# The causal mask of two attention stages: from products on TensorE to a select on GpSimd

### Which function is being tuned?

```python
scores = jnp.einsum('bhqd,bhkd->bhqk', Q, K) * scale
causal = jnp.triu(jnp.ones((s, s), dtype=bool), k=1)
scores = jnp.where(causal[None, None], -jnp.inf, scores)
attn = jax.nn.softmax(scores, axis=-1)
out = jnp.einsum('bhqk,bhkd->bhqd', attn, V)
```

### Which lines change?

The mask products and the constant that they used go away, and every score product now starts its accumulation itself. On a diagonal step GpSimd selects on the exponentials, in place: in the 128x128 square on the diagonal, two heads to an instruction, what lies beyond the causal limit becomes 0. `weigh` waits for both selects of its step. GpSimd's issuing of the output copies (layer 1) moves into the same loop over the steps. The mask of the maximum products stays.

```diff
-                def masks(s):
-
-                    u, qb, j = steps[s]
-                    if j < TPB * qb:
-                        return
-                    if s > 0:
-                        pe.wait_ge(exp_done.sem, 2 * s)
-                    at = span(s).start
-                    for g in range(G):
-                        pe.matmul(k.ps[:, g, at:at + P], k.ident_b[:, :], k.maskT_b[:, :],
-                                  start=True, stop=False, skip_group_check=True)
-
...
-                                      qf[at:at + K_S, slot, cols], start=not diagonal, stop=not whole,
+                                      qf[at:at + K_S, slot, cols], start=True, stop=not whole,
...
                     pe.wait_ge(exp_done.sem, 2 * s + 2)
+                    if s in diagonal_steps:
+                        pe.wait_ge(cut.sem, 2 * diagonal_steps.index(s) + 2)
...
-                masks(0)
...
-                    if s + 1 < NS:
-                        masks(s + 1)
                 weigh(NS - 1)
...
             def _(pool):
-                finish.gpsimd(pool, o_raw, evacuated, NBLOCKS)
+                for s in range(NS):
+                    for pair in range(2 if s in diagonal_steps else 0):
+                        e = expT[:, s % 2, 2 * pair:2 * pair + 2, span(s).start:span(s).start + P]
+                        pool.wait_ge(exp_done.sem, 2 * s + pair + 1)
+                        pool.affine_select(out=e, in_=e, compare_op=ALU.is_ge, fill=0.0, base=0,
+                                           pattern=[[0, 2], [1, P]], channel_multiplier=-1).then_inc(cut.sem, 1)
+                    if s > 0 and s - 1 in last_step:
+                        finish.gpsimd(pool, last_step.index(s - 1), o_raw, evacuated)
+                finish.gpsimd(pool, NBLOCKS - 1, o_raw, evacuated)
+                finish.close(pool, NBLOCKS)
```

More of the change, by code:

```diff
@@ L120, in __init__ @@
         self.ident_b = sb("ident_b", [P, P], BF16)
-        self.mask_b, self.maskT_b = sb("mask_b", [P, P], BF16), sb("maskT_b", [P, P], BF16)
+        self.mask_b = sb("mask_b", [P, P], BF16)
         self.mean_w = sb("mean_w", [P, P])
@@ L265, in _ @@
             dve.memset(k.eps[:, :], EPS).then_inc(k.stored.sem, 1)
-            dve.wait_ge(k.const.sem, 6)
+            dve.wait_ge(k.const.sem, 4)
             dve.tensor_copy(k.ident_b[:, :], k.ident[:, :]).then_inc(k.const.sem, 1)
@@ L272, in _ @@
             pool.memset(k.mask_b[:, :], 0.0).then_inc(k.const.sem, 1)
-            pool.memset(k.maskT_b[:, :], 0.0).then_inc(k.const.sem, 1)
-            pool.wait_ge(k.const.sem, 3)
+            pool.wait_ge(k.const.sem, 2)
             pool.affine_select(out=k.ident[:, :], in_=k.ident[:, :], compare_op=ALU.not_equal, fill=1.0,
@@ L279, in _ @@
                                base=0, pattern=[[-1, P]], channel_multiplier=1).then_inc(k.const.sem, 1)
-            pool.affine_select(out=k.maskT_b[:, :], in_=k.maskT_b[:, :], compare_op=ALU.is_ge, fill=NEG,
-                               base=0, pattern=[[1, P]], channel_multiplier=-1).then_inc(k.const.sem, 1)
 def layer0(core):
@@ L740, in attention @@
         scored, exp_done, used = tally("scored"), tally("exp_done"), tally("used")
-        evacuated = tally("evacuated")
+        evacuated, cut = tally("evacuated"), tally("cut")
+        diagonal_steps = [s for s, (u, qb, j) in enumerate(steps) if j >= TPB * qb]
         M_OPS = 4 if whole else 1
@@ L887, in score @@
                     b, slot, keys, cols = NB * u + qb, (NB * u + qb) % SLOTS_B, quads[u].keys, span(s)
-                    diagonal = j >= TPB * qb
                     if s > 0:
@@ L1032, in wait_taken, with gpsimd, close @@
         eng.wait_ge(self.moved[b % 2].sem, 16 * 2 * HEADS_AT_ONCE * (b // 2 + 1))
[L1034 to L1043, removed]
+    def gpsimd(self, pool, b, o_raw, evacuated):
+        u, cols = b // NB, slice(b % NB * TB, (b % NB + 1) * TB)
+        pool.wait_ge(evacuated.sem, b + 1)
+        for g in range(HEADS_AT_ONCE):
+            at, to = 32 * g, 16 * (HEADS_AT_ONCE * u + g)
+            pool.dma_start(self.o_c[to:to + 16, 0, cols], o_raw[at:at + 16, b % 2, 0, :])\
+                .then_inc(self.moved[b % 2].sem, 16)
+            pool.dma_start(self.s_c[to:to + 16, cols], o_raw[at + 16:at + 32, b % 2, 0, :])\
+                .then_inc(self.moved[b % 2].sem, 16)
+    def close(self, pool, blocks):
         for n in range(2):
@@ L1079, in wait_taken, with gpsimd, close @@
         eng.wait_ge(self.taken.sem, b + 1)
-    def gpsimd(self, pool, o_raw, evacuated, blocks):
-        pool.wait_ge(evacuated.sem, blocks)
+    def gpsimd(self, pool, b, o_raw, evacuated):
+        pass
+    def close(self, pool, blocks):
+        pass
     def vector(self, dve, b, part, o_raw, evacuated):
```

### What does the profiler show before the change?

One profiled execution on the slowest core, in us unless ns is written; L12 is line 12 of the kernel. 1 busy time (PEld: TensorE's weight loads), 2 busy tenths in 40 slices (PEclk: granted clock), 3 DMA queues, 4 the chain that ended last, 5 costly groups with the idle time before them and its releaser, 6 DMA issues. The chain is left out here.

```text
span 4575.9 us, 51980 instructions
## 1 busy us (share of the span) xinstructions
PE 4068.7 (89%) x20024; PEld 1705.8 (37%) x20024; DVE 2065.5 (45%) x3969; ACT 1324.0 (29%) x1885; POOL 189.6 (4%) x274
## 2 busy tenths in 40 slices
PE   6668999899997997999998559996889999999998
PEld 2223444344443321444457424442223333333333
DVE  7785000121122772222212344444666666776661
ACT  6775000111110452111112111110334444444442
POOL 0000000000000100111100320000000000000000
PEclk8788999999998896999999769997999999999999
DMA  3014000200001202000059741212120210001000
GB/s 107 28 37 168 27 9 0 89 10 14 14 14 23 37 15 80 35 20 15 12 215 354 245 157 61 69 63 77 48 52 20 52 29 23 23 15 28 22 4 37
DMA packets 131193, 268.60 MB, mean 59 GB/s; under 512 B 19541, under 2 KB 62421, under 8 KB 128561
## 3 DMA queue, kind: packets, MB, share of 16 engines
q1 hardware_dynamic: 107312, 216.70, 14.9%
q0 software_dynamic: 12288, 28.21, 2.1%
q10 hardware_dynamic: 11392, 20.98, 1.2%
HBM read 182.11 MB, written 89.06 MB: 59 GB/s over the span
## 5 line engine op out<-in xcount | busy, mean ns | idle before, releaser
L975 DVE TENSOR_REDUCE part_max<-ps 128x1 f32<-128x512 f32 (+2 forms) x1600 | 898.1, 604 | 481.5 <-PE ps L868 475.1
L956 ACT ACTIVATE expT<-ps 128x1024 f32<-128x1024 f32 (+3 forms) x800 | 672.9, 893 | 968.8 <-PE ps L903 822.0
L868 PE MATMUL ps<-kst,qst 128*128 128x512 bf16 (+4 forms) x1600 | 482.0, 363 | 41.7 <-DVE part_max L975 39.4
L897 PE MATMUL ps<-qf,kf 32*128 32x512 f32 (+6 forms) x3200 | 423.1, 599 | 20.6 <-ACT expT L956 10.0
L235 PE MATMUL ps<-xn,wa 128*128 128x512 f32 x768 | 350.1, 617 | 81.3 <-issue 57.5
L235 PE MATMUL ps<-xn,wf 128*128 128x512 f32 x832 | 360.9, 595 | 10.7 <-DVE wf L1315 10.7
L235 PE MATMUL ps<-xn_in,wf 128*128 128x512 f32 (+1 forms) x704 | 306.2, 597 | 24.2 <-DMA xn_in<-xn_saved 21.5
L917 PE MATMUL ps<-expT,ones 128*32 128x512 f32 (+3 forms) x2560 | 293.3, 530 | 0.0
L386 ACT ACTIVATE cand<-bit,table,step 128x264 f32<-128x264 int32 x512 | 259.2, 594 | 58.9 <-DVE bit L421 58.9
L235 PEld LDWEIGHTS ps<-xn,wa 128*128 128x128 f32 x768 | 151.7, 199 | 278.7 <-issue 256.4
L868 PEld LDWEIGHTS ps<-kst,qst 128*128 128x128 bf16 (+1 forms) x1600 | 134.5, 99 | 304.5 <-DVE part_max L975 234.6
(11 more groups left out here) (240 smaller groups left out, 4143.8 us busy)
## 6 DMA issues: line engine op xcount, KB each, us to landing
w_exp<-in_L_we SPq DMA_DIRECT2D x64, 768.0 KB, 5.5
slots_x<-zero SPq DMA_DIRECT2D x4, 4096.0 KB, 29.2
xe<-slots_x SPq DMA_DIRECT2D x64, 256.0 KB, 7.4
slots_y<-ye ACTq DMA_DIRECT2D x64, 256.0 KB, 6.5
qst<-q_p SPq DMA_DIRECT2D x128, 128.0 KB, 3.1
q_p<-halves SPq DMA_DIRECT2D x36, 256.0 KB, 2.7
idx<-in_L_idx SPq DMA_DIRECT2D x68, 132.0 KB, 2.1
wf<-in_L_wq SPq DMA_DIRECT2D x3, 2816.0 KB, 17.4
```

The costliest lines, as they stand in the source:

```text
L868: pe.matmul(k.ps[:, bank, 0:width], qst[0:K_M, b % 2, g, i * P:(i + 1) * P], kst[0:K_M, keys, 0 if quads[u].shared else g, c * TB:c * TB + ...
L897: m = pe.matmul(k.ps[:, g, cols], kf[at:at + K_S, keys, j * P:(j + 1) * P], qf[at:at + K_S, slot, cols], start=not diagonal, stop=not whol ...
L956: act.activation(expT[:, s % 2, heads, span(s)], k.ps[:, heads, span(s)], ACT.Exp, scale=scale).then_inc(exp_done.sem, 1)
L975: dve.tensor_reduce(part_max[:, b % 2, TPB * g + i, c:c + 1], k.ps[:, bank, 0:width], X_AXIS, ALU.max).then_inc(max_emptied.sem, 1)
```

### What were the times without the change?

| | value |
|---|---|
| time, median of 3 runs | 4584.69 us (4583.07 to 4593.23) |
| profiled execution, own time / span | 4577.66 us / 4575.9 us |
| mean granted TensorE clock | 0.935 |
| TensorE (PE) busy, whole span | 4068.7 us, 89% |
| VectorE (DVE) busy | 2065.5 us, 45% |
| ScalarE (ACT) busy | 1324.0 us, 29% |
| GpSimd (POOL) busy | 189.6 us, 4% |
| 3390 to 3800 us (layer 3's attention): PE / DVE / ACT / POOL busy | 396.97 / 281.14 / 179.40 / 0.00 of 410 us |
| granted clock in that stretch | 1.00 |
| 1480 to 1600 us (layer 1's attention): PE / DVE / ACT / POOL busy | 111.73 / 94.65 / 47.64 / 11.73 of 120 us |
| granted clock in that stretch | 0.85 |

### What happened to the run time?

The kernel needs nearly the same time, 0.34% less.

The changed kernel takes 4566.23 us (median of 8 runs, 4559.34 to 4583.72) against 4583.59 us for the kernel before (8 runs, 4575.56 to 4593.23). The ratio is 0.9966, with a 95% interval of 0.9952 to 0.9980: faster by 17 us, or 0.34%. The profiled execution took 4569.29 us (span 4567.6 us, mean granted clock 0.933).

The account below looks back on a forecast made before the run. TensorE was taken to set the pace in the attention stages. Diagonal steps give back 35 us, less 6 us allowed for VectorE, with the selects off the path: 4556 us, range 4541 to 4574.

Parts of the forecast that it names:

- What a step gives back: Each diagonal attention step: 0.31 us of mask products go, a 0.11 us gap stays, leaving 0.20 us; 129 steps counted so.
- the sum before any deduction: Gain over all 160 diagonal steps: 129 x 0.20 + 31 x 0.31 = 35 us.
- The steps that wait for the exponentials: Diagonal steps where TensorE sits waiting for exponentials: the whole 0.31 us goes, 31 times.
- The deduction of 6 us for VectorE: Allowance of 6 us taken off the gain for short steps where VectorE's maxima would hold TensorE instead.
- The selects off the path: Two GpSimd selects a diagonal step, at most 0.56 us each: 0.6 us of work falls into 2.5 us of slack.
- The 0.6 us for a stage's last step: The last step of each attention stage has no slack for the selects and costs about 0.6 us.
- The way to the other side: Selects slowed to 2 us beside VectorE: products wait about 1 us on 160 steps, about 4700 us; chance of slower 0.06.

### Why the forecast held, and where one of its steps failed

The forecast was 4556 us within 4541 to 4574, and 4566 us was measured: faster as forecast, inside the range, with 17 us gained where 29 were named. The gain comes from what the forecast named: without the four mask products TensorE reaches the scores of a diagonal step 0.21 us earlier, which is worth 34 us where nothing else holds it. Two things took part of it back, VectorE's row maxima (about 11 us, where the forecast had 6) and a lower granted clock (some 5 to 7 us, where it had nothing).

*What a step gives back* was said to be 0.20 us, as 0.31 us of mask products go and a gap of 0.11 us stays before the scores. The size held: from the same pair of maximum products to the scores, 0.75 us became 0.54. With VectorE made light (maxima over 128 columns, no reciprocals) a diagonal step of layer 3 became 0.21 us shorter, and the whole program 34.1 us faster, against 35 us in the sum before any deduction. The reading of the gap was lucky. In the trace of the kernel before it was taken from VectorE's start at 3701.01, which belongs to the earlier of two maximum products; the row of both runs from 3700.64 to 3701.18 us, past the start of the scores at 3701.12.

*The steps that wait for the exponentials* were to give back the whole 0.31 us, 31 times. The whole amount came where it can be seen: at the second step of each of five groups the interval between scores went from 3.72 to 3.39 us. The count was off. The 31 are records of weight loads (23) and of products (8) of the same steps, so there are 23 such steps, 12 of them in layer 1. That moves the sum by 0.9 us.

*The deduction of 6 us for VectorE* is the step that failed. Its mechanism was named, steps so short that VectorE's maxima hold TensorE, but the term was too small. In five groups of four heads, all at full clock, the change gave 10.4 us with VectorE at full work (799.51 to 789.13 us) and 17.0 us with VectorE light (780.77 to 763.77 us). So VectorE took 6.6 us there, which makes about 11 us for the eight groups of layer 3, an estimate from these five. It was priced as an exception, and it is the rule around each narrow step: a step of 256 or 128 queries gives TensorE less work, while in the steps shown it has four row maxima as the wider one has, so VectorE becomes the one that is waited for, and the 0.20 us turns into a wait. Behind steps of 512, 384, 256 and 128 queries the intervals between scores shrank by 0.22 to 0.23, 0.19, 0.08 and 0.00 us, and the interval from a step of 128 to one off the diagonal grew by 0.20 us; with VectorE light all gave 0.19 to 0.24 us, and that last one grew by only 0.03. VectorE was busy for only two thirds of the time there.

*Layer 1* gave 6.4 us with VectorE light, and 5.7 us between two kernels whose granted clock there was 0.84 and 0.83, one profile each. With the change in layer 1 alone the whole program's ratio was 1.0004 (0.9990 to 1.0017), so no gain can be seen; among executions of the same mean clock the medians differ by 4 to 7 us.

*The selects off the path*: right. One took 0.41 us, under the 0.56 us allowed, and the second was done 2.3 us before its reader. With the selects and their waits left out, five groups of heads took 788.95 us, against 789.13 us with them. The 0.6 us for a stage's last step came as said: ScalarE's last wait for TensorE in layer 3 grew from 0.80 to 1.40 us. The way to the other side, selects of 2 us beside a working VectorE, did not come.

*The clock* was not in the forecast. The changed kernel's executions had a mean granted clock of 0.932 (18 executions, 0.928 to 0.935), those of the kernel before 0.935 (39 executions, 0.932 to 0.937 and one at 0.944); with the mask products gone and no selects in their place it was 0.933 (10 executions). At equal clock (0.933 to 0.935) the change gave 22 to 24 us, so the lower clock took some 5 to 7 us, an estimate from these medians. With the 5 us that VectorE took beyond the deduction, this makes up about the 12 us that are missing from the 29. In these profiles a fall to half clock came after a stretch in which TensorE waited: with the change in layer 3 alone it was granted full speed in layer 1 at about 1508 us, was busy for only 3.85 us of the 5 us from 1507 on, waiting for VectorE, and ran the next 20 us at 0.51. The same happened in the changed kernel. The lower clock goes with the change over all these executions, but why stays open: the profile with the mask products in layer 1 shows the same fall.

The Trainium skill, "TensorE: Matmul & The Clock Gate", Part 1, says that "the default state is throttled, and activity releases the throttle". The traces agree in part: in the kernel before TensorE was busy for 4.57 of 5 us ahead of its rise at about 1516 us, but with the change in layer 3 alone it was busy for all of the 20 us from 1512 on and still ran at 0.51.

### What carries over to other kernels?

Taking work off the busiest engine pays only up to the next one that it exchanges buffers with, and this has to be judged step by step: VectorE was busy for two thirds of the stage and still took back over a third of the gain, 6.6 of 17.0 us in five groups, because it was the pace in the short steps. The quick test is to make the second engine light in both versions and compare again; in stretches at the same granted clock, the difference of the differences is what that engine holds. Before a difference of half a per cent is explained, the executions should be compared at equal clock as well: here 17 us became 22 to 24. Masking by an in-place select on an idle GpSimd was free here, where 2 to 3 us lay between the exponential and its reader; at the end of a stage, where nothing lies between, it cost 0.6 us.

### What did the runs show of the hardware?

By the profile, whose spans on GpSimd are rough, a select of 128x256 float32 on GpSimd took 406 ns (median), with nothing at work on VectorE as well as with VectorE reducing maxima from PSUM beside it; one of 128x128 took 282 ns during setup. Six of the 320 took 435 to 759 ns, the same six in both profiles of the changed kernel, and each lay for 0.22 to 0.49 us beside an addition or subtraction on VectorE with both inputs in SBUF. The longest, in the timeline of the changed kernel:

```profile
4232.04 0.69 DVE L1098 TENSOR_TENSOR x<-x,o_raw 128x512 f32<-128x512 f32 x1
4232.24 1.12 POOL L951 TENSOR_SCALAR_AFFINE_SELECT expT<-expT 128x256 f32<-128x256 f32 x2 [2.47 <-ACT expT L939]
```

The first of the two selects took 759 ns, and the pair 1.12 us in place of 0.81. Once a select started 25 ns ahead of such a subtraction on VectorE; it took 407 ns as ever, and the subtraction 519 ns in place of 280. The Trainium skill, "GPSIMD Engine Reference", Key points, says that GpSimd shares its SBUF interfaces with VectorE and contends with instructions of two SBUF inputs; the trace agrees, by 0.35 us for the 0.49 us that the longest select lay beside the addition.

The second surprise is the clock's weight: one and the same kernel took 283.6 and 296.4 us for layer 1's attention in two profiles, at granted clocks of 0.83 and 0.78. That is 13 us, against 17 us for the whole change.
